# An engine no-op ahead of each indirect gather on GpSimd's queue, in place of a one-column addition

## The edit

Per gather, GpSimd's queue holds an `engine_nop` where it held the one-column addition. With the additions go their 72 columns of `carrier`, the semaphore `rested` that the last addition of a tile incremented, and the wait on it at the next tile's start. The addition that opens each tile (in `carry_waits`) stays, and so do all gathers and all other engines' instructions.

```diff
-RUN, RESTS = 1, 1
...
-        carrier = sb("carrier", [128, 2 + SAMPLES // RUN * RESTS])
+        carrier = sb("carrier", [128, 2])
...
-        carrier_set, carried, rested = sem("carrier_set"), sem("carried"), sem("rested")
+        carrier_set, carried = sem("carrier_set"), sem("carried")
...
                     if positive(used):
                         pool.wait_ge(val_ready, used)
-                    if positive(u * SUB + t):
-                        pool.wait_ge(rested, u * SUB + t)
                     carry_waits(u * SUB + t)
                     for j in range(SAMPLES):
-                        if j % RUN == 0:
-                            for _ in range(RESTS):
-                                col = 2 + (j // RUN) * RESTS + _
-                                last = nc.gpsimd.tensor_tensor(carrier[:, col:col + 1], carrier[:, 0:1], carrier[:, 0:1], ALU.add)
-                            if j + RUN == SAMPLES:
-                                last.then_inc(rested, 1)
+                        nc.gpsimd.engine_nop()
                         nc.gpsimd.indirect_dma_start(
```

## The program it belongs to

```python
def attention(x, ...):                       # B, C, H, W = 4, 128, 64, 64; 4 heads of 32 channels
    q, k, v = jnp.split(jnp.einsum('bchw,oc->bohw', group_norm(x), qkv_w) + qkv_b, 3, axis=1)
    attn = jax.nn.softmax(jnp.einsum('bhqd,bhkd->bhqk', q, k) * 32 ** -0.5, axis=-1)
    o = jnp.einsum('bhqk,bhkd->bhqd', attn, v)
    return proj(o) + x

def deform(feat_l, feat_s, ...):
    offset_feat = conv2d(jnp.concatenate([feat_l, feat_s * 2], axis=1), W_off, pad=0)
    om = conv2d(offset_feat, W_om, pad=1) + b_om           # offsets and mask of 8 groups x 9 taps
    py, px = pixel + tap + offset
    y0, x0 = jnp.floor(py), jnp.floor(px); ly, lx = py - y0, px - x0
    val = gather(y0, x0) * ((1 - ly) * (1 - lx)) + gather(y0, x0 + 1) * ((1 - ly) * lx) \
        + gather(y0 + 1, x0) * (ly * (1 - lx)) + gather(y0 + 1, x0 + 1) * (ly * lx)
    out = jnp.einsum('bgckhw,ogck->bohw', val * mask, w)
    return jax.nn.relu(out + bias) + feat_l
```

## The kernel as it stood

| | |
|---|---|
| time, median of 3 executions | 19542.43 us (19525.19 to 19556.85) |
| the profiled execution's own time | 19538.47 us |
| its span | 19536.7 us |
| TensorE: matmul busy | 8713.3 us (45%) |
| VectorE busy | 5246.8 us (27%) |
| ScalarE busy | 2415.6 us (12%) |
| GpSimd busy | 10783.2 us (55%) |
| granted TensorE clock, mean | 0.665 of full speed |
| software DMA queue (the gathers) | 302.58 MB, 7.5% of 16 engines' span |

### Its profile

The page is one execution under the profiler, slowest core; times in us unless marked ns, Lnnn a source line. Parts: engine busy times, 40 slices in busy tenths (PEclk is TensorE's granted clock), DMA queues, the critical chain, the costliest instruction groups (busy, mean ns, idle before and its releaser), DMA issues.

```text
span 19536.7 us, 112464 instructions
## 1 busy us (share of the span) xinstructions
PE 8713.3 (45%) x34962; PEld 2848.9 (15%) x35536; DVE 5246.8 (27%) x5460; ACT 2415.6 (12%) x2844; POOL 10783.2 (55%) x18565
## 2 busy tenths in 40 slices
PE   5544444444444444444444444444444444444420
PEld 1111111111111111111111111111111111111110
DVE  4231233322233212323123332223312233212321
ACT  2111100111011111011110111101111011111000
POOL 0445565555655465554665555565455655465667
PEclk8666666667666666667666666666766666666655
DMA  2211010010100000001000000010100100000001
GB/s 78 58 49 53 17 22 20 19 43 17 23 19 20 18 22 17 21 20 39 21 18 21 20 19 20 17 23 19 41 20 17 23 19 20 18 22 17 22 19 23
DMA packets 474336, 493.92 MB, mean 25 GB/s; under 512 B 165809, under 2 KB 273713, under 8 KB 473649
## 3 DMA queue, kind: packets, MB, share of 16 engines
q0 software_dynamic: 294912, 302.58, 7.5%
q1 hardware_dynamic: 80816, 111.56, 2.1%
q10 hardware_dynamic: 97920, 71.35, 1.2%
HBM read 415.62 MB, written 69.21 MB: 25 GB/s over the span
## 4 chain that ended last, share of the span: by engine, by line
another core or an unknown queue 36%; PE 25%; issue 19%; DVE 14%; ACT 3%; DMA 1%; ACTq 1%; SPq 0%; DVEq 0%
DVE mx L628 7%; PE ring L454 4%; PE ring L480 4%; PE ring L479 3%; PE ps_o L491 3%; PE ps_l L494 3%; PE ring L515 3%; ACT p L364 2%; DVE val L729 2%; PE ps_x L531 2%; DVE g L726 1%; ACTq L332 1%; PE ps_x L526 1%; DVE shared L650 1%
## 5 line engine op out<-in xcount | busy, mean ns | idle before, releaser
L297 POOL DMA_INDIRECT g<-patches,idx x9216 | 8873.0, 963 | 1823.6 <-issue 1776.0
L271 POOL TENSOR_TENSOR carrier<-carrier 128x1 f32<-128x1 f32 x128 | 24.9, 194 | 6646.3 <-DVE val L729 5942.2
L479 PE MATMUL ring<-q,k 128*128 128x512 bf16 x3618 | 1662.6, 460 | 4349.3 <-ACT p L364 2356.2
L364 ACT ACTIVATE p<-ring 128x1024 f32<-128x1024 f32 x2048 | 2025.0, 1022 | 9183.1 <-remote 6449.4
L628 DVE TENSOR_REDUCE mx<-ring 128x1 f32<-128x1024 f32 x2048 | 2405.2, 1219 | 1536.9 <-PE ring L454 879.7
L454 PE MATMUL ring<-k,q 128*128 128x512 bf16 x4000 | 1743.3, 530 | 2237.8 <-DVE mx L628 1005.8
L480 PE MATMUL ring<-q,k 67*128 67x512 bf16 x4096 | 1883.2, 460 | 867.9 <-ACT p L364 466.8
L494 PE MATMUL ps_l<-p,ones_s 128*32 128x512 f32 x8192 | 1936.5, 655 | 652.9 <-issue 635.9
L294 POOL TENSOR_TENSOR carrier<-carrier 128x1 f32<-128x1 f32 x9216 | 1891.3, 205 | 258.2 <-issue 72.7
L736 DVE TENSOR_TENSOR feat_old<-feat_old,rl 128x128 f32<-128x128 f32 x128 | 36.6, 286 | 5732.2 <-ACT rl L381 5596.0
L650 DVE RECIPROCAL shared<-ps_l 128x512 f32<-128x512 f32 x32 | 107.4, 3358 | 5024.3 <-PE ps_l L494 5024.3
(11 more groups left out here) (94 smaller groups left out, 3073.9 us busy)
## 6 DMA issues: line engine op xcount, KB each, us to landing
g<-patches,idx POOLq DMA_INDIRECT x9216
patch_in<-in_fpad ACTq DMA_DIRECT2D x544, 64.0 KB
patches<-patch_out ACTq DMA_DIRECT2D x136, 256.0 KB
k<-k_parts SPq DMA_DIRECT2D x96, 256.0 KB
q<-q_parts SPq DMA_DIRECT2D x192, 128.0 KB
k_parts<-v SPq DMA_DIRECT2D x16, 768.0 KB
q_parts<-p SPq DMA_DIRECT2D x32, 384.0 KB
p<-in_x SPq DMA_DIRECT2D x4, 2048.0 KB, 8.5
```

The costliest lines, as they stand in the source:

```text
L297: nc.gpsimd.indirect_dma_start(out=g[:, t % 2, j, :], out_offset=None, in_=patches[b], in_offset=bass.IndirectOffsetOnAxis(ap=idx[:, t, j: ...
L364: nc.scalar.activation(p[:, n % 4, :, :], ring[u % 2][:, :, :], ACT.Exp, scale=SCALE)\
L479: mm(ring[u % 2][:, i, :], k1[:, h, n], q1[:, h, :], start=True, stop=False)
```

## Measured

Slower: a run takes 1.7% more time than it did.

The kernel with the no-ops took 19876.31 us (median of 8 executions, 19847.7 to 19888.69), against 19538.23 us for the kernel before on the same chip. The ratio is 1.0169, with a 95% interval of 1.0158 to 1.018: slower by 1.7%, clear of the noise.

What follows compares the result with a forecast made beforehand. The prediction took the time to follow the gather bursts' total length and how badly the other engines starve in them. Bursts 1400 us shorter, times 0.50, give back 700 us: 18840 us, between 17800 and 20200.

Steps and rivals of the forecast that it cites:

- the attention crawls beside the gathers: While GpSimd gathers, 20 us held one ScalarE and four TensorE instructions, against 12 and 89 with GpSimd idle.
- The share of burst time lost to the others: Half of the gather bursts' 12846 us, 0.50, if all 6449 us of ScalarE's unnamed exponential waits lie in them.
- the bursts shorten by about 1400 us: On GpSimd, 1891 us of additions go and as many cheaper no-ops come, shortening the gather bursts by about 1400 us.
- the quarter of an addition: Estimated cost of one no-op on GpSimd, which had no profile row, against an addition of 205 ns.
- the lost share as a constant: In the gather bursts, the share 0.50 stays unchanged, so 1400 us less of burst gives back 700 us.
- The three cases of the forecast: Others' loss in bursts: constant share gives back 700 us, fixed loss per gather nothing, fixed amount done per gather 1400 us.
- The way to the other side: No-op too short a pause on GpSimd: lost share 0.60 of 11450 us, loss 6870 us, time 19960 us; slower: chance 0.34.

## Review

### Why the prediction was wrong

**The main cause.** While GpSimd issues gathers close together, TensorE's semaphore increments and its next instructions come late, and ScalarE and VectorE wait for them. With one instruction ahead of each gather, how late depends on how far apart the gathers start. The addition kept them 1.333 us apart; the no-op lets them go 1.252 us apart. So 2031 fewer of the 34962 matmuls and 194 fewer of the 2048 exponentials were begun beside gathers, and the time outside the gather bursts grew by 380 us. A one-column memset in the addition's place, real work of GpSimd but as short (gathers 1.249 us apart), cost as much or more: 19862 us, 2.6% over the kernel before measured beside it. An addition of seven columns, 1.347 us apart, took 19156 us, 1% less than with one column. A one-column power in its place, 591 ns long and with gathers 1.785 us apart, let all the score matmuls' increments come within 15 ns. So with one instruction per gather it is the addition's length that was worth the 338 us, and not that it computes or writes anything. Why closely issued gathers delay TensorE isn't shown.

**That the attention crawls beside the gathers was right.** The prediction read this as what sets the time of a step. With one of each tile's 72 gathers left, and no no-ops, the kernel took 10281 us, and no exponential waited for a releaser without a name. The share of burst time lost to the others was put at 0.50 from ScalarE's 6449 us of unnamed waits alone; with 9250 us due to the gathers and 12848 us of bursts it is 0.72, and after the change 9595 of 12804 us, 0.75.

**The step that failed first: "the bursts shorten by about 1400 us".** They shortened by 44 us. The no-op was rightly taken to be cheap: no run shows the quarter of an addition that was put down for it, and the gathers stand 1.249 us apart with nothing between them, 1.252 us with the no-op. But the addition's 205 ns were not all there to be saved. Without it the usual distance fell by 0.081 us only, some 740 us over all distances. And GpSimd's own next instruction came late more often: distances over 0.3 us above the usual one went from 573 to 1169, and their excess from 520 to 1076 us, which took back most of the rest. The page before counted 1824 us of idle time ahead of the gathers; after the change it was 4080 us.

**The step that failed next: the lost share as a constant.** The forecast multiplied a shorter burst by an unchanged 0.50. In truth the share changed with what stood between the gathers: with the bursts as long as before, 598 exponentials instead of 792 and 12088 matmuls instead of 14119 began inside them. That is the step that turned the sign. The three cases of the forecast (700 us, none or 1400 us given back) all let GpSimd go faster at no cost to the others. With nothing at all between the gathers GpSimd spent 1253 us less on them than with the no-op, and the kernel took 20526 us, 4.7% more than the kernel before.

**The way to the other side, a slower kernel by a larger lost share, named the right mechanism** (a pause in which the others get through, and a no-op too short for it) and gave 19960 us. It came within 84 us of the measured 19876 us by luck: it had bursts of 11450 us with a share that rose by 0.10, and the measured ones are 12804 us long with a share that rose by 0.03. Its chance of 0.34 was too low. A sign in the trace before that spoke for it was that GpSimd had 5942 us of slack at L271, the addition that opens each tile: pace was something that GpSimd could give away, so a change that only makes it faster had nothing to gain but through the others.

**What stays open.** The distance isn't all. At about 1.25 us none, one, two and four no-ops gave 20526, 19876, 19155 and 17197 us, so added instructions help even where they lengthen the usual distance by 0.02 us at most. With two additions per gather, 1.471 us apart, distance and number rose together, and no run parts them. Nor does any run separate GpSimd's issuing from the transfers that the gathers start. Nor is it known what TensorE's and GpSimd's increments have in common that those of ScalarE and VectorE don't; no run isolated that path. The page "SBUF — State Buffer" of the Trainium skill, section "Who interferes with whom", says of the ports of SBUF that "PE and ACT never wait on anyone" and that DMA never contends with a compute engine. Here TensorE's work did go late beside GpSimd's gathers, its increments by up to 43 us in the kernel before; taken to mean that nothing on GpSimd delays TensorE, the sentence doesn't hold here, and the measurement decides. Whether an SBUF port has a part in it, no run here shows.

### What to carry to other kernels

An engine off the critical path can still cost the others by its pace: where GpSimd issues many indirect gathers and has slack (here 5942 us of waiting at the head of its tiles), try spending the slack on distance between them. Here two one-column additions per gather, 1.471 us apart instead of 1.333, took the kernel from 19602 to 14353 us, while a one-column power, 1.785 us apart, was already too much, as GpSimd then set the end at 17238 us. When ScalarE's waits are laid to no known releaser and TensorE's unblocked matmuls come one by one, look at the distance of the gathers before the busy shares.

### What was not expected of the hardware

- The step from one addition per gather to two moved the gathers by 0.138 us and the time by 27%; the longest delay of a score matmul's increment fell from 43.4 to 7.3 us, and at 1.785 us between gathers all came within 15 ns.
- Many of GpSimd's late distances and TensorE's late starts look like multiples of about 0.7 us: in the kernel before, GpSimd's late distances are most frequent at 2.1 and 2.8 us, and in the stretch from 10030 us TensorE's weight loads of L494 start 0.72, 1.42, 2.10 and 2.80 us apart.
- An engine no-op on GpSimd showed no time of its own: the gathers' usual distance was 1.252 us with it and 1.249 us without.
- A power of one column took GpSimd 591 ns and of four columns 1046 ns, an addition of one column 205 ns and of seven 213 ns.
